# FFN and self-attention prologue in one block, first norms inside the cross-attention

### What does this kernel compute?

```python
x = x + _L0_attn_ref(_layernorm(x), ...)
x = x + _L0_xattn_ref(ctx_1024, _layernorm(x), mask, ...)      # 16 heads of 64
x = x + _L0_ffn_ref(_layernorm(x), W_r, W_k, W_v, mu_r, mu_k)
x = x + _L1_attn_ref(_layernorm(x), Wq, bq, ...)               # causal, alibi, 16 heads of 8
x = x + _L1_xattn_ref(_layernorm(x), ctx_1024, ctx_1024, ...)
x = x + _L1_ffn_ref(_layernorm(x), ...)                        # 32 experts and a shared one

def _L0_ffn_ref(x, W_r, W_k, W_v, mu_r, mu_k):
    x_prev = jnp.concatenate([jnp.zeros((B, 1, C), x.dtype), x[:, :-1, :]], axis=1)
    xr = mu_r * x + (1.0 - mu_r) * x_prev
    xk = mu_k * x + (1.0 - mu_k) * x_prev
    r = jax.nn.sigmoid(jnp.einsum('btc,dc->btd', xr, W_r))
    k = jnp.square(jax.nn.relu(jnp.einsum('btc,dc->btd', xk, W_k)))
    return r * jnp.einsum('btc,dc->btd', k, W_v)
```

### What does the change do?

Roots of batches 0 to 2, batch 0's scaling and the mixed weights `wm` are made in the last steps of the first cross-attention. The FFN block and the block of the self-attention become one. K, R and V have one bank each. The roots for the self-attention are taken for batch 0 in the FFN, and for the others behind the value projection. The `high` halves stand behind the prologue's queries, and the `low` halves in the attention's steps.

```diff
@@ cross-attention, VectorE @@
+        def coefs(link, lo, hi):
+            for t in range(lo, hi):
+                ins = nc.vector.bn_aggr(mv[:, t, :], stats[:, t, :])
+            link(ins)
...
                                             xall[:, NT * b:NT * b + NT, :], ALU.add).then_inc(x_added, 1)
+                    dve.wait_ge(x_added, b + 1)
+                    for t in range(NT * b, NT * b + NT):
+                        ins = nc.vector.bn_stats(stats[:, t, :], xall[:, t, :])
+                    link(ins)
...
+                    if b == B - 1 and 20 <= s < 34:
+                        if s == 20:
+                            dve.wait_ge(normed_a, B)
+                            pieces = coefs(link, 0, NT * (B - 1))
+                        next(pieces, None)
@@ cross-attention, ScalarE, behind its last step @@
+                act.wait_ge(next_scaled, 1)
+                for t in range(NT):
+                    nc.scalar.activation(hn0[:, t, :], xall[:, t, :], ACT.Identity, bias=rs2[:, 0, t:t + 1],
+                                         scale=rs[:, 2, t:t + 1])
                 high_inverse(GROUPS // 2 - 1)
@@ one block: GpSimd @@
+                pool.wait_ge(f_al, 1)
+                nc.gpsimd.tensor_scalar(al[:, 0, :], jr[:], aslope[:, 0:1], None, ALU.mult).then_inc(f_al, 1)
+                nc.gpsimd.memset(kbd[:], 0.0).then_inc(a_kz, 1)
@@ one block: VectorE @@
+                norm_half(1)
+                norm_half(2)
+                for t in range(NT * (B - 1), NT * B):
+                    ins = nc.vector.bn_stats(stats[:, t, :], xall[:, t, :])
+                link(ins)
+                all_coefs(link, NT * (B - 1), NT * B)
+                norm_half(3)
+                square_k(0)
+                weigh_v(0)
+                square_k(1)
+                add_f(0)
+                dve.wait_ge(f_normed_a, B - 1)
+                all_coefs(link, 0, NT)
+                for t in (0, 1):
+                    ins = nc.vector.tensor_scalar(hn[:, 0, t, :], xall[:, t, :], mv[:, t, 0:1], rs[:, 2, t:t + 1],
+                                                  ALU.subtract, ALU.mult)
+                ins.then_inc(a_normed, 1)
+                weigh_v(1)
+                square_k(2)
+                add_f(1)
+                keep_side(("k", 0))
+                weigh_v(2)
+                low_k(0)
+                low_q(0)
+                square_k(3)
+                add_f(2)
+                keep_side(("k", 1))
+                low_k(1)
+                weigh_v(3)
+                low_q(1)
+                add_f(3)
                 keep_side(("k", 2))
                 for i in range(NI):
                     take_max(i)
                 keep_side(("v", 0))
+                all_coefs(link, NT, NT * B)
+                nc.vector.memset(rs[:, 1, 0:1], 0.0).then_inc(a_scaled, 1)
...
+                    if s == 4 and g < len(parts):
+                        low(g)
@@ one block: ScalarE @@
+                keep_h(0)
+                norm_half(1)
+                norm_half(2)
+                norm_half(3)
+                positive_k(0)
+                gate_r(0)
+                keep_h(1)
...
@@ one block: TensorE @@
+                turn_h(0)
+                receive(0)
+                turn_h(1)
+                value_f(0)
+                receive(1)
+                turn_f(0)
+                turn_h(2)
+                value_f(1)
+                receive(2)
+                turn_f(1)
+                make_side(("h", 0))
+                turn_h(3)
+                value_f(2)
+                make_side(("k", 0))
+                make_side(("q", 0))
+                receive(3)
+                turn_f(2)
+                make_side(("k", 1))
+                make_side(("q", 1))
+                value_f(3)
+                turn_f(3)
```

More of the change, by code:

```diff
@@ L111, in build @@
         cx = sb(top, "cx", [P, 5])
+        hn0 = sb(top, "hn0", [P, NT, D])
+        wm = sb(top, "wm", [P, 4, P])
         ident = sb(top, "ident", [P, P])
@@ L144, in build, with all_coefs @@
         ascale, q_rest, k_rest = (acol[:, 3 * AG + i:3 * AG + i + 1] for i in range(3))
+        def coefs(link, lo, hi):
+            for t in range(lo, hi):
+                ins = nc.vector.bn_aggr(mv[:, t, :], stats[:, t, :])
+            link(ins)
+            yield
+            S = slice(lo, hi)
+            v, y0, y1, t0, t1 = (rs[:, i, S] for i in range(5))
+            link(nc.vector.tensor_scalar(v, mv[:, S, 1], EPS, None, ALU.add))
+            yield
+            link(nc.vector.tensor_scalar(rsi[:, S], v.bitcast(I32), 1, None, ALU.logical_shift_right))
+            yield
+            link(nc.vector.tensor_scalar(y0.bitcast(I32), rsi[:, S], -1.0, RSQRT_MAGIC, ALU.mult, ALU.add))
+            yield
+            y, z = y0, y1
+            for _ in range(3):
+                link(nc.vector.scalar_tensor_tensor(t0, v, -0.5, y, ALU.mult, ALU.mult))
+                yield
+                link(nc.vector.tensor_tensor(t1, t0, y, ALU.mult))
+                yield
+                link(nc.vector.scalar_tensor_tensor(z, t1, 1.5, y, ALU.add, ALU.mult))
+                yield
+                y, z = z, y
+            link(nc.vector.scalar_tensor_tensor(rs2[:, 0, S], mv[:, S, 0], -1.0, y, ALU.mult, ALU.mult))
+        def all_coefs(link, lo, hi):
+            for _ in coefs(link, lo, hi):
+                pass
         def turn(dst_bank, src, n=NT):
@@ L415, in build @@
         setup_sems = next_stage()
+        next_scaled = sem("s_x1_next_scaled")
         (x_chain, normed, normed_a, scaled, hT_made1, f_made, f_kept, y_turned1, x_added, kvf_kept, kvh_kept, kvl_kept, qh_kept, kh_kept,
@@ L710, in _ @@
                         add_y(b - 1)
+                    if b == B - 1 and 20 <= s < 34:
[3 more added lines that the diff above has]
+                        next(pieces, None)
+                        if s == 33:
+                            nc.vector.memset(R[:, 0:1], 0.0).then_inc(next_scaled, 1)
                 invert(GROUPS // 2 - 1, slice(0, T)).then_inc(den_inv, 4)
@@ L798, in _ @@
                         keep_y(b - 1)
+                    if b == B - 1 and s in (22, 24, 26, 28):
+                        i = (s - 22) // 2
+                        nc.scalar.mul(wm[:, i, :], w_of[("L0_ffn_W_r", "L0_ffn_W_k")[i // 2]],
+                                      (c_of["L0_ffn_mu_r"], one_m_r, c_of["L0_ffn_mu_k"], one_m_k)[i])
                 act.wait_ge(pv_done, STEPS)
                 nc.scalar.copy(oT[:, (PAIRS - 1) % XP, :], psum[:, PVB, :]).then_inc(o_kept, 1)
+                act.wait_ge(next_scaled, 1)
+                for t in range(NT):
+                    nc.scalar.activation(hn0[:, t, :], xall[:, t, :], ACT.Identity, bias=rs2[:, 0, t:t + 1],
+                                         scale=rs[:, 2, t:t + 1])
                 high_inverse(GROUPS // 2 - 1)
@@ L981, in build @@
         x1_sems = next_stage()
-        (f_chain, f_scaled, f_normed, f_normed_a, f_wm, f_h, f_hk, f_r, f_k, f_rk, f_kr, f_kk, f_v, f_kept, f_y, f_added, f_al, f_w_in,
+        (f_scaled, f_normed, f_normed_a, f_h, f_hk, f_r, f_k, f_rk, f_kr, f_kk, f_v, f_kept, f_y, f_added, f_al, f_w_in,
          f_hi) = (sem("s_ffn_" + n) for n in (
-             "chain", "scaled", "normed", "normed_by_act", "weights_mixed", "hT_made", "hT_kept", "r_made", "k_made",
+             "scaled", "normed", "normed_by_act", "hT_made", "hT_kept", "r_made", "k_made",
              "r_kept", "k_positive", "k_kept", "v_made", "kept", "turned", "added", "alibi_ready", "moe_w_in", "moe_high_kept"))
@@ L1180, in build @@
              "scores_made", "exp_done", "masked", "pv_done", "o_kept", "bias_added"))
+        a_kz = sem("s_a1_keys_zeroed")
         a_kbd = [sem(f"s_a1_keys_spread{i}") for i in range(3)]
@@ L1198, in build @@
             yT = sb(ctx, "a1_yT", [P, T])
+            jr = sb(ctx, "ffn_jr", [P, T])
+            hs = sb(ctx, "ffn_h", [P, B, T + 1])
+            gu = sb(ctx, "ffn_gu", [P, 2, EP + 1, P])
+            dn = sb(ctx, "ffn_dn", [P, EP + 1, P])
+            fhn = pr[:, 0]
+            rg, kr, kq, ff = pr[:, 1, 0:2], pr[:, 1, 2:4], pr[:, 2, 0:2], pr[:, 2, 2:4]
+            HB, KB, RB, VB, YB = 0, 2, 3, 4, 7
+            half = (EP + 1) // 2
+            parts = [(gu_hi[:, i, c], gu_lo[:, i, c], gu[:, i, c]) for i in range(2)
+                     for c in (slice(0, half), slice(half, EP + 1))]
+            parts += [(dn_hi[:, c], dn_lo[:, c], dn[:, c]) for c in (slice(0, half), slice(half, EP + 1))]
             W0, S0, OB, X0 = 0, 2, 4, 5
-            PAIRED = ((0, 2), (2, 4))
             EXPS = [(0, 0), (0, 1), (1, 0), (1, 1), (2, None), (3, None)]
@@ L1228, in side_item @@
                 return None
-            order = [(x, bank) for x, bank in zip(PROLOGUE, (5, 6, 7, 2, 3, 4, 5))]
+            order = [(x, bank) for x, bank in zip(PROLOGUE, (5, 6, 5, 6, 5, 6, 5))]
             for n in range(-1, STEPS):
@@ L1257, in _ @@
             def _(sp):
-                clear_sems(sp, ffn_sems)
```

(161 more changed lines are left out.)

171 lines of the change are left out of this document (removed).

### What does the profiler show before the change?

The page is one execution under the profiler, slowest core; times in us unless marked ns, Lnnn a source line. Parts: engine busy times, 40 slices in busy tenths (PEclk is TensorE's granted clock), DMA queues, the critical chain, the costliest instruction groups (busy, mean ns, idle before and its releaser), DMA issues. The chain is left out here.

```text
span 1229.5 us, 17481 instructions
## 1 busy us (share of the span) xinstructions
PE 1056.6 (86%) x6149; PEld 427.5 (35%) x6162; DVE 774.5 (63%) x1572; ACT 622.7 (51%) x1083; POOL 531.8 (43%) x374
## 2 busy tenths in 40 slices
PE   3679999999999999999465889898868887689997
PEld 2223323332323232332132334343335544344443
DVE  6875574656565656540675667766449885856665
ACT  5345555555555545444242566655627654444453
POOL 5216655556556656575400212122228542145554
PEclk9799999999999999999697999999969999899998
DMA  4000000000000000000200000000000000000000
GB/s 154 1 1 1 1 1 1 1 1 1 1 1 2 1 1 1 1 1 1 110 0 9 9 10 14 10 10 9 6 0 1 2 1 2 0 1 10 10 4 14
DMA packets 10849, 12.35 MB, mean 10 GB/s; under 512 B 2005, under 2 KB 9739, under 8 KB 10507
## 3 DMA queue, kind: packets, MB, share of 16 engines
q1 hardware_dynamic: 10763, 11.22, 2.9%
HBM read 8.07 MB, written 1.05 MB: 7 GB/s over the span
## 5 line engine op out<-in xcount | busy, mean ns | idle before, releaser
L568 POOL TENSOR_TENSOR x_acc<-x_acc,x_p 128x1024 f32<-128x1024 f32 (+1 forms) x96 | 226.0, 2354 | 86.6 <-ACT x_p L784 85.5
L645 DVE TENSOR_REDUCE x_pm<-psum 128x2 f32<-128x1024 f32 x128 | 156.6, 1226 | 130.6 <-PE psum L69 130.5
L784 ACT ACTIVATE x_p<-psum 128x512 f32<-128x512 f32 x256 | 139.0, 595 | 160.7 <-PE psum L69 160.7
L69 PE MATMUL psum<-x_p,x_v 128*64 128x512 f32 (+1 forms) x640 | 173.8, 620 | 0.0
L1370 DVE TENSOR_REDUCE a_nm<-psum 128x2 f16<-128x768 f32 (+1 forms) x96 | 101.1, 1053 | 66.9 <-PE psum L69 66.5
L1283 POOL TENSOR_SCALAR_AFFINE_SELECT a_p<-a_p 128x512 f32<-128x512 f32 x64 | 40.6, 635 | 233.5 <-ACT a_p L1466 233.5
L568 POOL TENSOR_TENSOR x_acc<-x_p 128x1024 f32<-128x1024 f32 x32 | 75.2, 2350 | 150.2 <-ACT x_p L784 150.2
L2046 POOL TENSOR_TENSOR moe_hl<-moe_hm,moe_hh 128x512 f16<-128x512 f32 x68 | 79.0, 1162 | 118.2 <-ACT moe_hh L2172 118.2
L1466 ACT ACTIVATE a_p<-psum 128x1024 f32<-128x1024 f32 (+1 forms) x96 | 84.6, 881 | 86.7 <-PE psum L69 85.7
L1731 POOL TENSOR_TENSOR x_e<-x_e,x_ge 128x462 f32<-128x462 f32 (+1 forms) x48 | 50.4, 1055 | 55.6 <-ACT x_e L1861 55.5
L2178 ACT ACTIVATE moe_sg<-psum 128x512 f32<-128x512 f32 x68 | 40.6, 597 | 65.8 <-PE psum L69 65.4
(11 more groups left out here) (386 smaller groups left out, 2196.0 us busy)
## 6 DMA issues: line engine op xcount, KB each, us to landing
ffn_gu<-in_gate_up SPq DMA_DIRECT2D x1, 2176.0 KB, 8.4
a_kbd<-a_kg SPq DMA_DIRECT2D x64, 32.0 KB, 1.8
ffn_dn<-in_down SPq DMA_DIRECT2D x1, 1088.0 KB, 10.6
xall<-in_x SPq DMA_DIRECT2D x4, 256.0 KB, 3.5
out<-xall SPq DMA_DIRECT2D x4, 256.0 KB, 2.3
wT<-in_square SPq DMA_DIRECT2D x1, 704.0 KB, 6.4
xw<-in_L_xattn_Wq SPq DMA_DIRECT2D x1, 512.0 KB, 6.3
xw<-in_L_xattn_Wk SPq DMA_DIRECT2D x1, 512.0 KB, 7.2
```

Of the source, the lines that this page charges most:

```text
L69: return nc.tensor.matmul(o, lhsT, rhs, start=start, stop=stop, skip_group_check=True)
L568: nc.gpsimd.tensor_tensor(dst, first, pr[0:k, c, :, :], ALU.add).then_inc(sum_done, 1)
L645: ins = nc.vector.tensor_reduce(pm[:, g, c, k::2, 0], psum[:, w:w + 2, :], AX.X, ALU.max)
L784: nc.scalar.activation(pr[0:k, c, e, :], psum[0:k, S0 + e, :], ACT.Exp, bias=mcol[0:C, b:b + 1] if c == NT else 0.0).then_inc(exp_done, 1)
```

### How fast was the old version?

| | |
|---|---|
| time, median of 3 runs | 1232.06 us (1231.89 to 1235.08) |
| profiled execution, its own time | 1231.23 us |
| profiled execution, span | 1229.5 us |
| TensorE busy | 1056.6 us (86%) |
| VectorE busy | 774.5 us (63%) |
| ScalarE busy | 622.7 us (51%) |
| GpSimd busy | 531.8 us (43%) |
| mean granted TensorE clock | 0.949 |
| FFN block | about 600.4 to 643.3 us |
| prologue of the self-attention, to its first scores | 643.3 to 677.1 us |

### What did the forecast say?

No engine was taken as the bound, but one chain between the two attentions: 58.7 us would become about 40 us, 19 us less. With 3.7 and 1 us given back, net 14 us: 1218 us, between 1211 and 1226.

### Did it help?

Change in run time: -0.8%.

| | before | after |
|---|---|---|
| time, median | 1232.18 us (4 runs, 1231.89 to 1235.08) | 1223.77 us (4 runs, 1221.03 to 1224.29) |
| ratio of after to before | | 0.992, 95% interval 0.9902 to 0.9939 |
| profiled execution, its own time | 1231.23 us | 1221.03 us |
| profiled execution, span | 1229.5 us | 1219.3 us |
| last reciprocal of the cross-attention starts | 586.01 us | 587.09 us |

The kernel became 8.4 us faster by the medians and 10.2 us by the two spans; the profiled execution was the fastest of its four. The spans split by the four events of the table (differences of its rows): 1.1 us lost up to the last reciprocal, 16.5 us gained from there to the first product of maxima (73.05 to 56.58 us), 4.1 us given back up to the first scores (18.03 to 22.16 us), and 1.1 us given back later.

The account below looks back on a forecast made before the run.

Parts of the forecast that it names:

- merging the blocks: Between the two attentions: second roots, scaling, turn and projections, 15.8 us, would lie inside the FFN's waits.
- The early part in the cross-attention: Block start to first turn: batch 0 normalised while VectorE inverts the last denominators, 9.8 us shrinking to about 2.3 us.
- the body: FFN from first turn to its end, 33.1 us before: estimated 37 us after, with under 1 us behind it.
- slower rival: GpSimd's tables beside VectorE's scaling, one-bank FFN and low clock stretch the body 20 us, low halves stall: 1240 us; chance 0.04.
- The clock: In the merged block: low TensorE clock, named only within the 20 us body stretch of the 1240 us case.
- Roots ahead of the first scores: Other batches' roots between two reductions ahead of the first scores: 3.7 us given back if all counts.
- Low halves in the attention's steps: Six low halves of 1.24 us move into the attention's steps, where VectorE has short waits: 1 us charged.
- The extra statistics and roots fall into idle time: In the cross-attention's steps: the added statistics and roots fall into idle time, with no cost charged.

Follow-up runs that it names:

- the merged block alone: The change with GpSimd's zeroing held back and the early part in the cross-attention undone: 1221.98 us, ratio 0.9906; with the zeroing early again 1225.40 us, ratio 0.9937.

### Why was the prediction right or wrong?

The forecast was 1218 us with a range of 1211 to 1226 and a gain of 14 us; the change took the kernel from 1232.2 to 1223.8 us, a gain of 8.4 us.

**Main cause of the gain: merging the blocks, right in kind.** The forecast said that the stretch between the two attentions is a chain over five engines and that the self-attention's roots, turn and projections would fall into the FFN's waits. The rows of the change show it: the self-attention's turn and first projection lie ahead of the FFN's last products, and from the FFN's last turn to the first product of maxima it is 0.5 us (643.18 to 643.67), where it was 20.4 us (638.71 to 659.06). With GpSimd's zeroing of the key tile where the change has it and nothing made early, the time from the last reciprocal of the cross-attention to the first product of maxima fell from 73.05 to 60.01 us, and the kernel took 1225.40 us, beside 1232.81 for the kernel before and 1223.46 for the change. So 13.0 of the 16.5 us by which the change shortened this stretch come without the early part. With the zeroing held back as well it was 57.05 us and the kernel took 1221.98 us.

Not all of the 13.0 us need be overlap, for that run also moves the six low halves out of the FFN, where VectorE made them between its steps. The kernel before:

```profile
628.96 0.69 DVE L1077 TENSOR_TENSOR ffn_kq<-psum,ffn_kr 128x512 f32<-128x512 f32 x1
629.70 1.12 PE L69 MATMUL psum<-ffn_kq,wT 128*128 128x512 f32 x2 [1.41 <-DVE ffn_kq L1077]
...
636.11 1.12 PE L69 MATMUL psum<-ffn_kq,wT 128*128 128x512 f32 x2 [1.41 <-DVE ffn_kq L1077]
...
641.77 0.69 DVE L1061 TENSOR_TENSOR xall<-psum,xall 128x512 f32<-128x512 f32 x1
```

The square of batch 2 (628.96 us) stood behind two low halves though its Relu had ended at 626.77 us, and TensorE waited 1.41 us for it; it was the same with batch 3 (636.11 us). The last addition (641.77 us) stood behind the last two halves though its turn had ended at 639.34 us. An estimate from these rows: up to 5.3 us of the 13.0 (1.41 + 1.41 + 2.43) could come from moving the halves away, and would come in two blocks as well. No run separates them, and the forecast priced the halves only where they went, not where they left.

**The early part in the cross-attention: right that it helps, but less than its part of the sum.** Roots, weights and batch 0's scaling were moved into the last steps of the cross-attention, so that the first turn comes at once. The forecast shortened the way to the first turn by 7.5 us (9.8 to 2.3). From the last reciprocal to the first turn it fell by 8.5 us (24.17 to 15.64), but the later normalisations still stood ahead of the first Relu. Measured on top of the merge, the early part shortened the stretch by 3.4 or 4.7 us with the zeroing early (60.01 to 56.58 and, in a second profiled execution, 55.35) and by 6.4 us with it held (57.05 to 50.63). By the medians it was worth 1.9 us (1225.40 to 1223.46) and 7.4 us (1221.98 to 1214.58).

**The step that failed: "the body", 37 us.** From the merged block's first turn to the end of the FFN's work 37 us were forecast, with under 1 us behind it to the first product of maxima; measured were 40.9 us for both (602.73 to 643.67). The forecast knew that GpSimd fills its tables beside VectorE, but kept this for its slower rival and looked only at the scaling; the sum had no term for it. A root instruction on four columns took 4.32 us and ended with the 5.28 us zeroing. Before, the same zeroing also held VectorE, in the scaling of the later batches (two of the eight, which overlap, took 5.86 and 5.67 us), but at 616.90 us VectorE went on with the square of batch 0, whose Relu had ended at 616.87 us: nothing waited for it. The change put the roots of batch 3 ahead of the first Relu, and with that the same stall on the path. With the zeroing held back and the tables ahead of it, the stretch fell by 5.95 us and the kernel took 1214.58 us. That is 3.69 us of stall (the instruction took 4.32 us and then 0.63 us, of which 0.46 us were still waiting) and about 2 us of TensorE's clock: the second batch's eight products took 3.70 instead of 5.72 us. In the second profiled execution of the change they took 4.20 us after almost the same wait (5.46 us), so the clock's part was 2.0 us in one execution and 0.5 us in the other; the stall is what came both times.

Without the stall the body was too high in the forecast: with the zeroing held, first turn to first product of maxima took 34.8 us (602.40 to 637.20). So the body was priced 2 to 3 us too high for the chain that the forecast had in mind, and 3 to 4 us too low for the one that ran: part of the stall was covered by chance.

**The clock: named for a slower outcome, with no term in the sum.** In the 5.7 us of the second batch's products the granted clock was 0.62 of full speed, so mostly the lower of its two levels (1.2 and 2.4 GHz), after TensorE had stood still for 5.64 us; in the second execution, after 5.46 us, it was 0.86. With a wait of 1.64 us in its place it was 1.00, the upper level.

The Trainium skill, "SBUF — State Buffer", section "Who interferes with whom", says that a `tensor_scalar` of VectorE in a two-port mode and GpSimd share one pair of ports, and that whoever comes first keeps it for the whole instruction. The trace agrees for the zeroing: three tensor_scalar instructions that began 1.0, 1.0 and 2.8 us into it ended within 0.03 us of its end. In the kernel before, two scalings began 0.56 and 0.31 us ahead of the zeroing, beside GpSimd's last tensor_scalar, and ended 0.08 and 0.15 us behind its end; which of GpSimd's two instructions stopped them first is not shown. For GpSimd's own tensor_scalar, about 1.55 us each, the trace agrees only in part. With the zeroing held, the first root instruction (0.63 us) ended with the one beside it, both at 606.2 us. The next root instruction began 0.08 us into the one after that and ended after 0.62 us, and the third took 0.17 us, while GpSimd's ran on. There the measurement decides.

**Roots ahead of the first scores, 3.7 us forecast, right.** From the first product of maxima to the first scores 4.1 us were given back (18.03 to 22.16 us). With these roots spread into VectorE's waits that stretch was 2.9 us shorter (22.46 to 19.54 us). The remaining 1.5 us (19.54 against 18.03 us) may be TensorE's clock, which was 0.81 in this stretch before, 0.74 with the roots spread and 0.72 in the change; in the second profiled execution of the change it was 0.60 and the stretch took 23.53 us. No run separates it. The whole time did not show the saving.

**Low halves in the attention's steps, 1 us forecast, right.** From the first scores to the statistics behind the first attention batch in which all six were made, the change took 90.9 us and the kernel before 90.1 us.

**"The extra statistics and roots fall into idle time": wrong by about 1 us.** VectorE was busy for only 28.2 of the last 86 us there in the kernel before, but from the first addition of the cross-attention to its last reciprocal the four executions with the early part took 319.0 to 319.3 us and the three without it 317.7 to 318.1 us. Which of the moved pieces costs it was not tried. A further cost lies behind the last reciprocal: the statistics of batch 3 are taken twice, the first time as VectorE's last work in the cross-attention (0.87 us). From the start of the last addition to `x` to the first instruction of the merged block it was 2.4 us with them (600.30 to 602.71) and 1.3 us without (600.30 to 601.59, with the early part left out), and TensorE's first turn comes 0.02 us behind that start. So about 1.1 us look avoidable by leaving them out; no run tried it.

The sum from the profiled executions: 1.1 us lost before the last reciprocal, 16.5 us gained, 4.1 and 1.1 us given back, 10.2 us in all. By the medians it is 8.4 us, since the profiled execution was the fastest of its four. A second profiled execution of the change (span 1222.0 us) had the stretch at 55.35 us, and was longer before and behind it. Why executions of one kernel differ by 3 us outside the changed part is open. Behind the first scores the second layer's cross-attention took about 1.2 us longer than before, with the same code, and the cause is open too.

### What carries over to other kernels?

When work moves ahead of a step that others wait for, look again at every engine that runs beside it: a stall that cost nothing in the old place (5.86 us in one scaling) can be the longest wait of the new chain (4.32 us in one root instruction). A zeroing that nothing needs for another 25 us is put behind the instructions that would wait for it, here with one semaphore wait, and this shortened the stretch by 4.7 to 6.0 us, where the whole early part gave 3.4 to 6.4 us. When work leaves a stage, price it in both places: the low halves were priced where they went (1 us), but in the old place up to 5.3 us may have stood behind them. And a shorter wait can give more than itself, for TensorE's clock was higher behind it, by 2.0 us of products in one execution and 0.5 us in another.

### What did the runs show of the hardware that was not expected?

- GpSimd's zeroing (128x6144 fp16, 5.22 to 5.28 us) held a VectorE tensor_scalar of only four columns for its whole rest (4.32 us instead of 0.17). VectorE's statistics of 16 tiles beside another zeroing of GpSimd (128x4096 fp32, 3.51 us, in the kernel before) ran on: 2.98 us for 15, as beside GpSimd's tensor_scalar in the merged block alone.
- Beside GpSimd's tensor_scalar (about 1.55 us each) it was only a part. In the seven profiled executions a VectorE instruction of 4 or 16 columns began 0.07 to 0.25 us into one of them fourteen times, and each time it ended 0.70 to 0.73 us after GpSimd's start; one of the same size behind it took 0.16 to 0.18 us. Instructions with two tensors as input were held in the same way as tensor_scalar.
- A stop of 5.64 us on TensorE was followed by eight products in 5.72 us, one of 5.46 us in the same kernel by eight in 4.20 us, and one of 1.64 us by eight in 3.70 us.
